# Graph layer of a two-layer network: two sets of one-hot slots, edge scores after the second window, counting ahead of the y rows, no zero products

### What does this kernel compute?

```python
# first layer; src, dst: the ends of 40000 edges
agg = segment_sum(x[src], dst) / max(count(dst), 1)
h = x @ w_self.T + agg @ w_neigh.T + bias
x = layernorm(x + relu(layernorm(h) * gamma + beta))
# conditioning of the second layer
ph = noise_levels * freqs
emb = concat([sin(ph), cos(ph)])
cond = silu(emb @ f_w1 + f_b1) @ f_w2 + f_b2
```

### What was edited?

The one-hot tiles get a second set of four slots; a window uses the set of its parity, with a semaphore for each set. The zero product behind a count product goes. VectorE forms the edge scores of the tile before after the second window, not after the first. In the first tile the y rows come behind the counting: two after the first window, two after the second, four after the third, two in the next tile. The noise angles are computed partly before the edge ids and partly between them, and their load is issued second.

```diff
-        oh_src = sb("oh_src", [P, SLOTS, P], F16)
-        oh_key = sb("oh_key", [P, SLOTS, WCOLS], F16)
+        oh_src = sb("oh_src", [P, 2, SLOTS, P], F16)
+        oh_key = sb("oh_key", [P, 2, SLOTS, WCOLS], F16)
...
+        counted = [sem("counted_even"), sem("counted_odd")]
...
@@ scalar
+            act.wait_ge(angle_ready, 1)
+            act.activation(emb, turns, ACT.Sin, scale=6.283185307179586).then_inc(emb_ready, 1)
             act.wait_ge(ld_xT, 16)
...
-            for t in range(Y_EARLY):
-                y_high(t)
+            y_high(0)
+            y_high(1)
+            (the three activations of the silu stand here now)
             for t in range(NT + 2):
                 if t < NT:
                     counts(t, 0)
                 if t == 0:
-                    y_high(4)
-                    y_high(5)
+                    y_high(2)
+                    y_high(3)
+                if t == 1:
+                    y_high(8)
+                    y_high(9)
...
                 if t == 0:
-                    y_high(8)
-                    y_high(9)
+                    for i in range(4, 8):
+                        y_high(i)
@@ vector
+            dve.wait_ge(ld_noise, 16)
+            dve.wait_ge(ld_first, 16)
+            (four of the seven angle operations, then the ids; the other three behind the copies of ids)
             dve.wait_ge(ld_ids, 16 * 7)
...
             def window(t, w, before):
...
+                own = k % 2
+                skipped = dve.snap(before - turned[own])
                 with dve.Fori(before, end) as j:
                     i = dve.snap(...)
+                    used = dve.snap(nc.s_assert_within((j - skipped) & 8191, ...))
                     for slot in range(SLOTS):
                         if slot % 2 == 0:
-                            dve.wait_ge(counted, j * SLOTS + (slot + 2))
-                        dve.tensor_scalar(oh_src[:, slot, :], ...)
-                        dve.tensor_scalar(oh_key[:, slot, 0:cols], ...).then_inc(onehots, 1)
+                            dve.wait_ge(counted[own], used * SLOTS + (slot + 2))
+                        dve.tensor_scalar(oh_src[:, own, slot, :], ...)
+                        dve.tensor_scalar(oh_key[:, own, slot, 0:cols], ...).then_inc(onehots, 1)
+                turned[own] = dve.snap(end - skipped)
...
                 if t < NT:
                     before = window(t, 0, before)
                 if t == 0:
-                    y_low(4)
-                    y_low(5)
+                    features_low()
...
-                if 1 <= t <= NT:
-                    no_edges(t - 1)
                 if t >= 2:
                     finish(t - 2)
                 if t < NT:
                     before = window(t, 1, before)
                 if t == 0:
-                    y_low(6)
-                    y_low(7)
+                    self_low()
+                    y_low(0)
+                    y_low(1)
...
+                if 1 <= t <= NT:
+                    no_edges(t - 1)
                 if t < NT:
                     before = window(t, 2, before)
                 if t == 0:
-                    y_low(8)
-                    y_low(9)
+                    y_low(2)
+                    y_low(3)
...
+                    for i in range(4, 8):
+                        y_low(i)
@@ tensor, window
-                        pe.matmul(count_bank[w][:, 0:cols], oh_src[:, slot, :], oh_key[:, slot, 0:cols], start=False,
-                                  stop=False).then_inc(counted, 1)
-                        pe.matmul(count_bank[w][:, 0:cols], zeros[:, 0:P], zeros[:, 0:cols], start=False, stop=False)
+                        pe.matmul(count_bank[w][:, 0:cols], oh_src[:, k % 2, slot, :], oh_key[:, k % 2, slot, 0:cols], start=False,
+                                  stop=False).then_inc(counted[k % 2], 1)
@@ tensor, order
-            for t in range(Y_EARLY):
-                neighbour_rows(t)
...
                 if t < NT:
                     start = window(t, 0, start)
                 if t == 0:
-                    neighbour_rows(4)
-                    neighbour_rows(5)
+                    (the products with f1 stand here now)
+                    neighbour_rows(0)
+                    neighbour_rows(1)
+                if t == 1:
+                    neighbour_rows(8)
+                    neighbour_rows(9)
...
                 if t == 0:
-                    neighbour_rows(6)
-                    neighbour_rows(7)
+                    neighbour_rows(2)
+                    neighbour_rows(3)
...
                 if t == 0:
-                    neighbour_rows(8)
-                    neighbour_rows(9)
                     (the products with f2)
+                    for i in range(4, 8):
+                        neighbour_rows(i)
```

More of the change, by code:

```diff
@@ L52 @@
 WCOLS = 43 * NT
-Y_EARLY = 4
 C_FREQ, C_PHASE, C_ONE, C_TLO, C_THI, C_UPTO = 0, 1, 2, 3, 4, 5
@@ L151, in graph_layer @@
         self_bank, degree_bank = p_t[:, 0:D], p_t[:, 2 * 512:2 * 512 + 1]
-        ld_const, ld_ids, ld_noise, ld_f, ld_x, ld_xT, ld_self, ld_neigh, ld_vec = (
-            sem(n) for n in ("ld_const", "ld_ids", "ld_noise", "ld_f", "ld_x", "ld_xT", "ld_self", "ld_neigh", "ld_vec"))
+        ld_const, ld_first, ld_ids, ld_noise, ld_f, ld_x, ld_xT, ld_self, ld_neigh, ld_vec = (
+            sem(n) for n in ("ld_const", "ld_first", "ld_ids", "ld_noise", "ld_f", "ld_x", "ld_xT", "ld_self", "ld_neigh", "ld_vec"))
         padded = sem("padded")
@@ L165, in graph_layer @@
         y_done, y_hi_done, y_lo_done = sem("y_done"), sem("y_hi_done"), sem("y_lo_done")
-        onehots, counted, cnt_done, keys_moved = sem("onehots"), sem("counted"), sem("cnt_done"), sem("keys_moved")
+        onehots, cnt_done, keys_moved = sem("onehots"), sem("cnt_done"), sem("keys_moved")
+        counted = [sem("counted_even"), sem("counted_odd")]
         logs_done, no_edge_done, scores_set, c_copied, c_hi_done, c_lo_done = sem("logs_done"), sem("no_edge_done"), sem("scores_set"), sem("c_copied"), sem("c_hi_done"), sem("c_lo_done")
@@ L259, in _ @@
         def _(act):
-            act.dma_start(const[:], io["const"]).then_inc(ld_const, 16)
+            act.dma_start(const[:], io["const"]).then_inc(ld_first, 16)
+            act.wait_ge(padded, 2)
+            act.dma_start(emb[:, 0:N], io["noise"].partition_broadcast(2 * FREQ)).then_inc(ld_noise, 16)
             act.dma_start(ident[:], io["ident"]).then_inc(ld_const, 16)
             act.dma_start(pair_no[:], io["pair_no"].partition_broadcast(NW)).then_inc(ld_const, 16)
-            act.wait_ge(padded, 2)
-            act.dma_start(emb[:, 0:N], io["noise"].partition_broadcast(2 * FREQ)).then_inc(ld_noise, 16)
             act.dma_start(iota[:], io["iota"].partition_broadcast(P)).then_inc(ld_const, 16)
@@ L317, in _ @@
             act.wait_ge(padded, 12)
-            for t in range(Y_EARLY):
-                y_high(t)
-            act.wait_ge(angle_ready, 1)
-            act.activation(emb, turns, ACT.Sin, scale=6.283185307179586).then_inc(emb_ready, 1)
+            y_high(0)
+            y_high(1)
+            act.wait_ge(z_ready, 1)
+            act.activation(angles[0:CE, :], noise[0:CE, :], ACT.Exp, scale=-1.0).then_inc(e_ready, 1)
+            act.wait_ge(e_ready, 1)
+            act.activation(angles[0:CE, :], angles[0:CE, :], ACT.Ln, bias=tiny[0:CE, 1:2]).then_inc(e_ready, 1)
+            act.wait_ge(e_ready, 2)
+            act.activation(angles[0:CE, :], angles[0:CE, :], ACT.Exp, scale=-1.0).then_inc(e_ready, 1)
             for t in range(NT + 2):
@@ L337, in _ @@
                     counts(t, 1)
-                if t == 0:
-                    y_high(6)
-                    y_high(7)
                 if t < NT:
@@ L358, in link @@
                 dve.wait_ge(dv, chain[0])
+            nf = 2 * FREQ
+            dve.wait_ge(ld_noise, 16)
+            dve.wait_ge(ld_first, 16)
+            link(dve.tensor_scalar(turns, emb, const[0:nf, C_FREQ:C_FREQ + 1], None, ALU.mult))
+            link(dve.tensor_scalar(emb, turns, MAGIC, MAGIC, ALU.add, ALU.subtract))
+            link(dve.tensor_tensor(turns, turns, emb, ALU.subtract))
+            link(dve.tensor_scalar(turns, turns, const[0:nf, C_PHASE:C_PHASE + 1], None, ALU.add))
             dve.wait_ge(ld_ids, 16 * 7)
@@ L373, in _ @@
                 dve.tensor_copy(ids[:, i, :], bank[i][:, 0:NG * P]).then_inc(ids_ready, 1)
+            link(dve.tensor_scalar(emb, turns, MAGIC, MAGIC, ALU.add, ALU.subtract))
+            link(dve.tensor_tensor(turns, turns, emb, ALU.subtract))
+            half = 0.49999994
+            dve.tensor_scalar(turns, turns, half, -half, ALU.min, ALU.max).then_inc(angle_ready, 1)
             dve.wait_ge(ids_ready, 2)
@@ L379, in _ @@
             link(dve.scalar_tensor_tensor(ids[:, 1, :], ids[:, 1, :], float(NT), ids[:, 2, :], ALU.mult, ALU.add))
-            dve.wait_ge(ld_const, 64)
+            dve.wait_ge(ld_const, 48)
             dve.wait_ge(span_T, 2)
```

(50 more changed lines are left out.)

### Where does the old version spend its time?

How to read it: one execution, slowest core, us unless ns; L and a number is a source line. 1 busy time by engine, 2 the same in 40 slices (tenths; PEclk the granted TensorE clock), 3 DMA queues, 4 the chain that set the end, 5 groups by cost and what they waited for, 6 DMA issues and landing times.

```text
span 1770.6 us, 29726 instructions
## 1 busy us (share of the span) xinstructions
PE 1591.1 (90%) x9490; PEld 891.5 (50%) x9490; DVE 1116.9 (63%) x2480; ACT 842.9 (48%) x1170; POOL 708.6 (40%) x614
## 2 busy tenths in 40 slices
PE   4798888886699999899999989999998999999987
PEld 1333333332346666554666555556666454666653
DVE  6467777776745566765566585655557664555665
ACT  2412111112556566545566564455656445656653
POOL 0001111112444564625454482534447434455552
PEclk8799999999799999999999999999999999999999
DMA  5000000000447887402777780067779203788631
GB/s 200 1 1 1 0 1 1 1 1 13 161 78 131 155 157 136 120 1 50 143 143 130 126 181 7 10 127 137 138 124 177 67 1 78 131 156 149 119 90 58
DMA packets 450746, 154.92 MB, mean 87 GB/s; under 512 B 423302, under 2 KB 434324, under 8 KB 450593
## 3 DMA queue, kind: packets, MB, share of 16 engines
q1 hardware_dynamic: 449746, 151.76, 43.0%
q10 hardware_dynamic: 847, 1.30, 0.3%
HBM read 42.96 MB, written 5.18 MB: 27 GB/s over the span
## 4 chain that ended last, share of the span: by engine, by line
PE 51%; issue 6%; DVE 5%; ACT 5%; DMA 3%; POOL 3%; SPq 2%; POOLq 0%; DVEq 0%; ACTq 0%
PE ps L1548 6%; PE ps L68 5%; PE ps L69 5%; PE ps L70 5%; PE psA L1528 4%; PE psB L1528 4%; PE psA L68 3%; PE psA L69 3%; PE psA L70 3%; DMA pT<-p 3%; PE psB L68 2%; PE psB L69 2%; PE psB L70 2%; PE ps L1562 2%; ACT pr L1157 2%
## 5 line engine op out<-in xcount | busy, mean ns | idle before, releaser
L1038 POOL TENSOR_TENSOR p<-pr,p 128x1280 f16<-128x1280 f32 x160 | 424.0, 2653 | 434.4 <-ACT p L1164 415.2
L1164 ACT ACTIVATE p<-pr 128x1280 f16<-128x1280 f32 x160 | 203.2, 1270 | 17.7 <-DMA pT<-p 4.1
L629 PE MATMUL count<-oh_key,oh_src 128*128 128x430 f16 (+1 forms) x432 | 161.7, 374 | 48.0 <-DVE oh_key L448 47.6
L1548 PE MATMUL ps<-pT,v 128*128 128x256 f16 (+3 forms) x1600 | 183.9, 270 | 11.9 <-DMA pT<-p 11.7
L1548 PEld LDWEIGHTS ps<-pT,v 128*128 128x128 f16 (+1 forms) x1600 | 154.7, 98 | 47.2 <-issue 20.2
L1357 DVE SCALAR_TENSOR_TENSOR x<-ps,small,x 128x512 f32<-128x512 f32 (+1 forms) x160 | 119.7, 748 | 92.4 <-PE ps L70 92.3
L245 POOL TENSOR_TENSOR c_lo<-c_all,c_hi 128x430 f16<-128x430 f32 (+1 forms) x30 | 37.0, 1235 | 351.4 <-ACT c_hi L299 351.4
L447 DVE TENSOR_SCALAR oh_src<-iota,ids 128x128 f16<-128x128 f16 x432 | 109.9, 255 | 87.7 <-PE count L629 69.7
L1157 ACT ACTIVATE pr<-psB,small 128x1250 f32<-128x1250 f32 (+1 forms) x80 | 104.1, 1301 | 119.7 <-DVE small L1322 119.5
L631 PE MATMUL count<-zeros 128*128 128x430 f16 (+1 forms) x432 | 159.2, 368 | 0.0
L1157 ACT ACTIVATE pr<-psA,small 128x1250 f32<-128x1250 f32 x80 | 103.3, 1292 | 103.0 <-DVE small L1322 103.0
(11 more groups left out here) (272 smaller groups left out, 3561.1 us busy)
## 6 DMA issues: line engine op xcount, KB each, us to landing
wstage<-in_m_w SPq DMA_DIRECT2D x16, 512.0 KB
pT<-p SPq DMA_TRANSPOSE x320, 3.6
wstage<-in_w_cond SPq DMA_DIRECT2D x8, 512.0 KB
pT<-in_wv SPq DMA_DIRECT2D x32, 128.0 KB, 3.2
pT<-in_wo SPq DMA_DIRECT2D x32, 128.0 KB, 2.8
wstage<-in_wq SPq DMA_DIRECT2D x6, 512.0 KB
wstage<-in_wk SPq DMA_DIRECT2D x6, 512.0 KB
x_scratch<-x SPq DMA_DIRECT2D x1, 2560.0 KB, 8.7
```

The costliest lines, as they stand in the source:

```text
L629: pe.matmul(count_bank[w][:, 0:cols], oh_src[:, slot, :], oh_key[:, slot, 0:cols], start=False, stop=False).then_inc(counted, 1)
L1038: pool.tensor_tensor(p16[:, n % 2, 1, :], pr[:, n % 2, :], p16[:, n % 2, 0, :], ALU.subtract).then_inc(p16_lo, 1)
L1164: act.activation(p16[:, n % 2, 0, :], pr[:, n % 2, :], ACT.Copy).then_inc(p16_hi, 1)
L1548: pe.matmul(ps6[:, 0:w], v[0:r, half, d, h * P:(h + 1) * P], p[0:r, 0, d, 0:w], start=d == 0 and half == 0, stop=False)
```

### What were the times without the change?

| what | value |
|---|---|
| median of 3 runs | 1769.31 us (1767.18 to 1772.36) |
| the profiled execution | 1772.53 us, span 1770.6 us |
| mean granted TensorE clock | 0.969 |
| TensorE busy | 1591.1 us (90%) |
| VectorE busy | 1116.9 us (63%) |
| ScalarE busy | 842.9 us (48%) |
| GpSimd busy | 708.6 us (40%) |
| count products (line 629) | 432, 161.7 us |
| zero products behind them (line 631) | 432, 159.2 us |
| `oh_src` (line 447), `oh_key` (line 448) | 432 each, 109.9 us and 141.2 us |

### Faster or slower?

Run time went up by 1.9%.

The kernel after takes 1804.09 us (median of 4 runs, 1802.85 to 1808.09) against 1770.84 us before: ratio 1.0192, 95% interval 1.0169 to 1.0215. It is slower by 33 us where 1724 us was forecast.

The account below looks back on a forecast made before the run. In the graph layer VectorE builds one-hots and TensorE multiplies them; whichever waits last sets the tile. 1769.3 - 42 - 10 - 4 + 6 + 5 = about 1724 us, likely between 1702 and 1750.

Parts of the forecast that it names:

- 6 us for added register work in about 108 loop passes: In VectorE's counting loop: added register work costs 6 us over about 108 passes, an estimate.
- A gap of 0.23 us between passes is loop overhead that stays: In VectorE's counting loop: 96 gaps of 0.23 us, 22 us of the 69.7 us of waits, are loop overhead and remain.
- About 42 us of waits go in the tiles: In the counting stretch: of 47.7 us of real VectorE waits for TensorE to free slots, 6 us stay and about 42 go.
- 14 us in the first tile: First tile: half the 20.0 us of waits for y rows go, 10 us, plus 4 us from noise angles in idle time.
- 5 us for the clock: TensorE in the tiles: without zero products, neighbour and self products may run at the lower clock level, costing 5 us.
- worst case of 1809 us: Whole stretch at the lower clock, wide products 0.2 us longer, none hidden: 90 us instead of 5; chance of slower 0.06.

### Why was the prediction wrong?

**The main cause.** The change gives each set of slots its own semaphore, and VectorE must compute in registers how many passes its set has seen. The source has a subtraction and a mask in every pass for it and two values carried from window to window. But the built program stores neither value: every pass works out a chain of subtractions back to the first window again, one operation longer with each window. The loop of the fourth window has 37 register operations and that of the thirtieth 63; without this work each has 33 (32 in the first). Two sets without the register work (TensorE raises the other set's semaphore instead, by numbers written into the kernel for these edges) took 1743.3 us against 1804.1 us with it: it costs 61 us. In the tiles 1 to 9, all but the first, it is 352.2 against 296.3 us, 55.9 us more.

The rows add up to about that. Nine tiles hold 97 passes in 27 windows, so 70 passes follow another in their window. Added up, these 70 starts stand 209.8 us behind the start before them, and 167.0 us without the register work; VectorE's idle time ahead of the 27 windows is 30.6 us and 16.2 us. Together that is 57.2 us. Not all of it is spent in registers: with zero products in the kernel after, at a granted clock of 1.00, the 209.8 us are 186.9 us, and the 30.6 us stay; so some 23 us of the 57.2 us come with the lower clock (0.77). What grows with the chain are the passes: 2.02 us in the eighth window and 2.71 us in the 29th, where without the work they take 1.76 to 1.77 us (one of the six 2.12 us). The same lines added to the kernel before, where one set makes the chain grow twice as fast, took passes from 2.00 to 3.64 us and the kernel from 1771.2 to 1843.7 us.

**The step that failed: "6 us for added register work in about 108 loop passes".** It was an estimate of 0.06 us a pass. At about 0.033 us an operation (an estimate from the growth of the passes), 0.06 us pays for the two operations that the source shows, but the loops carry from 1 operation more in the first window to 30 more in the last. A pass became 0.25 us longer in the eighth window and 0.94 us in the 29th. Measured, the work cost 61 us, ten times the term, and it alone turns the sign: without it the whole change would have been 27 us faster than before.

**"A gap of 0.23 us between passes is loop overhead that stays."** Half wrong. Inside a pass the slots are spaced 0.41 us apart, and from the last slot to the next pass it was 0.55 us with neither zero products nor register work, so 0.14 us is the loop. With zero products a pass took 1.95 us, without them 1.76 us, so another 0.19 us was a wait for TensorE. The Trainium skill, page "Advanced Engine Details and Errata", section "Control Flow Timing", gives about 108 ns for a compare-and-branch; the 0.14 us at a loop's turn is in keeping with that.

**"About 42 us of waits go in the tiles."** Too large, even without the register work. With only the new order of scores, y rows and angles, the nine tiles took 293.4 us in place of 310.9 us: 17.5 us. The second set added nothing that shows: 1743.3 us with two sets and 1746.2 us with one, intervals overlapping. The missing zero products left the tiles nearly as they were, 291.3 us. Of the 69.7 us of waits for count products the prediction left 28 us (22 us of loop gaps and 6 us); with two sets and no register work 45.1 us were left, over 20 to 400 us:

```profile
DVE oh_src L448 <- PE count L638: 45.1, 29, 4.7
```

About half of that, 22 us, stands ahead of the second pass of the third windows: 1.3 to 4.4 us each, in place of 3.2 to 3.4 us before. A set holds the four slots of one pass, so with two sets too this pass waits for products of the first pass, and those stand behind the neighbour products in TensorE's order. Besides, the new order moves two waits for y rows from the first tile into the second, 5.43 and 1.90 us in the kernel after.

**"14 us in the first tile" (10 us of waits for y rows and 4 us at the start).** Right for that tile: the second tile's first one-hot moved from 109.20 to 95.00 us, and the waits for y rows inside the first tile fell from 21.1 to 9.7 us. But 7.3 us of them only moved on into the second tile, so that they fell by 4 us in all; the sum of the prediction has no term for that. What the earlier noise angles gave of the 4 us no run separates.

**"5 us for the clock", and its worst case of 1809 us.** The clock was the named danger, and 1804 us is close to the 1809 us of that case, in which the whole stretch runs at the lower clock. That is luck: the register work, which that case leaves at its 6 us, is the larger share. Putting the zero products back into the kernel after raised the granted clock from 0.77 to 1.00 and took away 31 us, to 1773.1 us. Without register work the same zero products were worth only about 8 us (1737.9 against 1746.2 us), and in the old order 11 us (1770.8 against 1782.4 us). The 23 us between 31 and 8 have two sources that no run separates. Beside short passes the zero products also cost something, the wait of 0.19 us: 13 us at most over 70 passes (an estimate), which long passes hide. And the long passes lower the clock further, 0.77 against 0.87 without the register work. At the end of one window they leave TensorE idle 1.09 us between passes in place of 0.42 us, and there the neighbour products behind it begin at the 1.2 GHz level. The Trainium skill, page "TensorE: Matmul & The Clock Gate", section "What's actually happening", says that the engine's default is the half rate and that activity releases it; the trace agrees in so far as the same product took 0.63 us behind the longer idle stretches and 0.38 us behind the shorter ones. With zero products the register work and the second set cost 35 us (1737.9 to 1773.1 us), without them 58 us (1746.2 to 1804.1 us).

**In sum.** By whole times, one step after the other: new order, 1770.8 to 1737.9 us; zero products gone, to 1746.2 us; second set, to 1743.3 us; its register work, to 1804.1 us. The sizes hold for this order of steps, as the register work and the zero products change each other's worth.

### What carries over to other kernels?

Register arithmetic in a dynamic loop is paid in each pass, in front of the first instruction that waits for it, when the loop's engine is the one that bounds: price it from the gap between passes. A value carried from loop to loop through register expressions may be worked out anew in every pass; passes that grow along the kernel (here 2.02 to 2.71 us) are the sign of it. Whether storing the count in a register of its own would have been enough was not run. Letting a semaphore carry the count was run, with counts fixed for these edges, and took away 61 us; one set, which needs neither, gave the fastest kernel (1737.9 us, with zero products). A gap that the profile puts down to another engine's product is checked against that product's end before it is called a wait. Work that only keeps TensorE busy is judged together with the length of the loop around it: it was worth 8 us beside short passes and 31 us beside long ones.

### What was not expected of the hardware?

A register operation on VectorE, which no row of the profile shows as busy time, added about 0.033 us to a loop pass (an estimate): 0.69 us for 21 operations with two sets, 1.6 us for 50 with one. In one pass read closely the profile puts a gap of 0.55 us down to a count product that had ended 0.75 us before the pass began. Behind a vector instruction of 1.49 us the same chain was nearly hidden: windows that follow the edge scores began after 0 to 0.41 us of idle time, the others of the later tiles after 1.22 to 2.30 us. And the granted clock of TensorE in the tiles fell from 0.87 to 0.77 by register work on another engine: ahead of one fall to the lower level TensorE's idle stretches were 0.27 and 1.09 us.
